# Two blocks built without GpSimd's drain at their end: an attention and mixture-of-experts kernel

**Profile.** How to read it: one execution, slowest core, us unless ns; L and a number is a source line. 1 busy time by engine, 2 the same in 40 slices (tenths; PEclk the granted TensorE clock), 3 DMA queues, 4 the chain that set the end, 5 groups by cost and what they waited for, 6 DMA issues and landing times. The chain is left out here.

```text
span 927.9 us, 19863 instructions
## 1 busy us (share of the span) xinstructions
PE 840.3 (91%) x5492; PEld 755.1 (81%) x5493; DVE 566.7 (61%) x1330; ACT 383.8 (41%) x929; POOL 385.6 (42%) x464
## 2 busy tenths in 40 slices
PE   7899879999622899999999999999999999999993
PEld 6677657777521899999999999999999999999982
DVE  1356778788540765775585577558557657755551
ACT  0133456676320443534444444443435444444440
POOL 1012177777770233533363353336335335333333
PEclk9999989899655999999999999999999999999996
DMA  9503022332354144325224322522432533223222
GB/s 345 220 1 127 24 104 106 136 118 108 127 156 160 56 91 93 47 46 136 47 46 112 70 46 46 136 46 46 101 81 46 125 57 47 46 47 47 46 35 23
DMA packets 51271, 81.18 MB, mean 87 GB/s; under 512 B 5184, under 2 KB 43040, under 8 KB 50592
## 3 DMA queue, kind: packets, MB, share of 16 engines
q0 software_dynamic: 19584, 26.67, 17.2%
q1 hardware_dynamic: 30256, 52.87, 17.1%
q10 hardware_dynamic: 1392, 1.19, 0.5%
HBM read 45.32 MB, written 35.38 MB: 87 GB/s over the span
## 5 line engine op out<-in xcount | busy, mean ns | idle before, releaser
L1344 PE MATMUL bank<-w2hl,hh 128*128 128x512 f32 x800 | 286.1, 399 | 3.5 <-DVE y L1281 3.5
L1169 POOL DMA_INDIRECT out<-y,meta_i x104 | 168.5, 1620 | 263.2 <-DVE y L1288 241.1
L1329 PE MATMUL bank<-xh,w1h 128*128 128x256 f32 (+1 forms) x832 | 235.2, 283 | 6.5 <-issue 4.9
L1329 PE MATMUL bank<-xl,w1h 128*128 128x256 f32 (+1 forms) x832 | 236.3, 284 | 0.0
L1329 PE MATMUL bank<-xh,w1l 128*128 128x256 f32 (+1 forms) x832 | 235.6, 283 | 0.0
L1220 ACT ACTIVATE hid<-bank,b_s 128x256 f32<-128x256 f32 (+1 forms) x416 | 170.7, 463 | 137.6 <-PE bank L1329 124.1
L1346 PE MATMUL bank<-w2hl,hl 128*128 128x256 f32 x800 | 224.5, 281 | 0.0
L1344 PEld LDWEIGHTS bank<-w2hl,hh 128*128 128x128 f32 x800 | 151.1, 189 | 36.8 <-issue 2.7
L1329 PEld LDWEIGHTS bank<-xh,w1h 128*128 128x128 f32 x832 | 159.3, 191 | 10.2 <-issue 8.4
L1252 DVE TENSOR_TENSOR xl<-bank,xh 128x512 fp32r<-128x512 f32 x53 | 36.6, 691 | 201.7 <-ACT xh L1201 201.4
L1329 PEld LDWEIGHTS bank<-xh,w1l 128*128 128x128 f32 x832 | 158.2, 190 | 0.0
(11 more groups left out here) (151 smaller groups left out, 1054.1 us busy)
## 6 DMA issues: line engine op xcount, KB each, us to landing
raw<-in_w SPq DMA_DIRECT2D x16, 1024.0 KB, 7.4
xe<-expert_lists SPq DMA_DIRECT2D x53, 265.0 KB, 2.8
out<-h_all SPq DMA_DIRECT2D x12, 512.0 KB
h_all<-in_txt SPq DMA_DIRECT2D x1, 4096.0 KB, 27.7
px<-in_xp SPq DMA_DIRECT2D x2, 1536.0 KB, 12.8
out<-y,meta_i POOLq DMA_INDIRECT x104, 3.8
px<-in_xp SPq DMA_DIRECT2D x2, 768.0 KB, 9.6
raw<-in_xp SPq DMA_DIRECT2D x1, 1536.0 KB, 17.4
```

Source lines behind the costliest of these rows:

```text
L1169: nc.gpsimd.indirect_dma_start(out=out, out_offset=bass.IndirectOffsetOnAxis(ap=meta_i[:, s:s + 1], axis=0), in_=y[:, s, :], in_offset=Non ...
L1329: last = nc.tensor.matmul(bank_s[c // 2][:, TILE * (c % 2):TILE * (c % 2) + n], w[:, d, P * c:P * c + P], x[:, d, 0:n], start=(d == 0 and ...
L1344: nc.tensor.matmul(bank_y[s][:], hh[:, c, P * s:P * s + P], w2hl[k][:, c, :], start=(c == 0), stop=False)
```

**Starting point.**

| of the kernel before | value |
|---|---|
| median of 3 runs | 931.0 us (930.14 to 933.76) |
| the profiled execution's own time | 929.98 us |
| span of its profile | 927.9 us |
| TensorE matmul busy | 840.3 us (91% of the span) |
| VectorE, ScalarE, GpSimd busy | 566.7, 383.8, 385.6 us |
| matmul busy from 240 to 300 us | 21.06 of 60 us, granted clock 0.50 |
| matmul busy from 300 to 350 us | 47.20 of 50 us, granted clock 0.95 |

**Reference program.**

```python
h = _L0_tok_ref(x, tok_W, tok_b, pos_emb)            # patches @ W.T + b + pos
h = jnp.concatenate([h, txt], axis=1)                # (128, 48, 256)
h = h + _L0_attn_ref(_layernorm(h), ...)             # cumsum over tokens, rank-64 products
h = h + _L0_ffn_ref(_layernorm(h), ...)
def _L0_ffn_ref(x, W_gate, W1, b1, W2, b2):
    gate = jnp.einsum('bsd,de->bse', x, W_gate)
    kth = jax.lax.top_k(gate, K)[0][..., -1:]        # K = 2 of E = 8
    mask = jax.nn.softmax(jnp.where(gate >= kth, gate, -jnp.inf), axis=-1)
    h = jax.nn.relu(jnp.einsum('bsd,edh->bseh', x, W1) + b1)
    y = jnp.einsum('bseh,ehd->bsed', h, W2) + b2
    return (y * mask[..., None]).mean(axis=-2)
```

**Patch.** Both blocks are opened with `no_gpsimd_drain=True`. As the language defines it, a block's end is an all-engine barrier, before which GpSimd drains its engine that generates DMA descriptors. With the argument that drain is left out, the other engines retire with a plain drain, and the barrier is made of semaphores only. No instruction inside either block differs. The program's own waits stay: GpSimd waits for all its scatters in the first block (`scattered`), SyncE and ScalarE for their padding rows (`pads_out`).

```diff
@@ attention
-        block = st.enter_context(nc.Block())
+        block = st.enter_context(nc.Block(no_gpsimd_drain=True))
```

**Forecast.** The prediction took the second block's first list load, awaited by TensorE, as the path. Two drains of 4.4 us give at most 8.8 us, counted as 8: 931.0 - 8 = 923.0 us, 917.5 to 929 in 8 of 10 cases.

**Effect.** The edit saved 1.6% of the run time.

| | before | after |
|---|---|---|
| median | 930.57 us (4 runs, 929.26 to 933.76) | 915.72 us (4 runs, 914.95 to 916.83) |
| the profiled execution's own time | 929.98 us | 914.95 us |
| its span | 927.9 us | 912.4 us |

The ratio of after to before is 0.9836, with a 95% interval from 0.9808 to 0.9864: the kernel became 14.85 us faster by the medians. The same instructions run in both blocks, in the same order on each engine.

The account below looks back on a forecast made before the run.

Parts of the forecast that it names:

- the length of GpSimd's drain: At each block's end, the drain before the barrier was taken as 4.4 us, 8.8 us at most for both.
- the path: Between the blocks, TensorE idles 31.46 us awaiting the first list load; moving that load moves all 630 us behind it.
- 2 us stay for the barrier: At each block's end, the barrier that remains was estimated at 2 us of the 6.4 us.
- the bound of the second end: From the last instruction, 921.54 us, to the span's end, 927.9 us: drain and barrier together at most about 6.4 us.
- 11.1 us of silence: Between the blocks, from about 281.2 us to the list load's issue at 292.36 us, no engine computes and no byte moves.
- the closing of the execution: After the span, part of the second end's gain may return, so 8 us were counted instead of 8.8 us.
- The rival: At the block ends, drains of about 1 us each and unloaded code costing 3 us more: 932 us; no separate chance given.

**Why the prediction was right in direction and wrong in size.**

The forecast was 923.0 us, 917.5 to 929, that is, 8 us off 931.0 us; 915.72 us was measured, 14.85 us less than before. The direction and the place were right, one term of the sum, the length of GpSimd's drain, was too small.

- *Nothing but the two block ends changes, and the second block's first load, of list rows, is the path.* Right. The load came 7.96 us earlier after the first block's last scatter, and TensorE's wait for it fell from 31.46 to 23.52 us.
- *The drain takes 4.4 us, once at each end, since drain and barrier share at most the 6.4 us behind the last instruction, of which 2 us stay for the barrier; 8.8 us at most.* This is the step that failed, in two ways. The barrier was over-sized: of the 6.4 us at the second end the drain alone took 6.24 us, and 0.2 us are left for barrier and closing once it is gone. And the bound of the second end was carried over to the first, where the drain took 7.92 us, more than the 6.4 us that were to bound it with the barrier. So the drains were worth 14.15 us in place of 8.8. The estimate had split a silent stretch by assumption, where the trace before had the split: the view of the line at which the block ends lists GpSimd's drains with 7917 and 6237 ns.
- *Between the end of the transfers at 281.2 us and the load's issue lie 11.1 us of silence.* They were 10.4 us, since bytes still moved until close to 282.0 us; the sum didn't use this length. The trace divides it into 2.0 us until GpSimd's drain began at 284.0, 7.92 us of drain, 0.2 us of barrier and 0.3 us to the issue.
- *Part of the second end's gain may return in the closing of the execution.* Only a little, if at all. With the second end's drain removed alone the kernel took 923.04 us against 930.67 us; by the interval that is a gain of 5.7 to 8.9 us, which holds the whole 6.24 us. The time outside the span was 2.1 us in the profiled execution before and 1.8 to 2.6 us in the four executions after.
- *The rival: drains of about 1 us each, and a start that meets unloaded code and costs 3 us more.* Neither happened. The drains took 7.92 and 6.24 us, and no run here shows a start that costs 3 us. In the kernel before, SyncE issued its first load 0.3 us after it passed the barrier (292.1 to 292.36), and in the changed one as well (283.6 to 283.94); from there to the first matmul it was 2.88 and 2.97 us.

The main cause of the faster time is the removal of two GpSimd instructions that every engine waited for: drains of 7.92 and 6.24 us, 14.15 us together, of the 14.85 us by which the median fell. With only the first drain put back by hand, and the new barrier kept, the kernel took 925.32 us instead of 915.72, and the list load was again 15.81 us behind the last scatter, so at the first end it is the drain and not the form of the barrier. At the second end no run separates the two; there the trace shows the drain's end at 927.7 us and the span's at 927.9. With a drain of 7.92 us set behind the first barrier, instead of ahead of it, the kernel took 917.43 us, and from the list load to the end it was 628.9 us against 628.5 us without it, so it is the waiting of all engines for it and not its existence. What stays open is the remaining 0.7 us of the medians, which is within their uncertainty.

The Trainium skill, page "Perfetto Trace Analysis", section "Sequencer-only Instruction (DRAIN, etc)", says that the row of such an instruction covers its execution alone, without the wait for a semaphore ahead of it. By that the 7917 ns are the drain's own time; the trace agrees, since the list load moved by 7.96 us when it went.

**What to carry to other kernels.**

A stretch in which no engine is busy and no byte moves isn't to be divided by assumption: ask the trace for the line that ends the block, where the sequencers' drains and semaphores stand with their durations, and see which engine arrives last. If the program waits for its own transfers by semaphores anyway, as here for every scatter, a drain ahead of a barrier that all engines meet, on the engine that arrives there last, adds its whole length to the time, as the 7.92 us did here; behind the barrier, mostly in the shadow of a load, the same drain added nothing that could be told apart. Size each such end from its own rows, not from the other end.

**What the runs showed of the hardware.**

A drain of GpSimd took long although its transfers had landed: it began at 284.0 us, when the DMA engines had moved nothing since 282.0 us and GpSimd's last data instruction had ended at 278.03 us, and still took 7.92 us. In the first block its length went with the number of indirect DMAs that GpSimd had issued since the last drain: 0.04 us right behind another drain, 1.65 us after 16, 3.32 and 3.60 us after 40, and 7917 ns, to the nanosecond, in five kernels after 96. The other engines' drains lasted as long as their own work still ran: at the same end VectorE's took 3.34 us and ended at 273.4 us, 0.1 us behind VectorE's last instruction, and SyncE's and ScalarE's, with nothing left to wait for, took 7 and 8 ns. The Trainium skill, page "DMA: Bandwidth & Descriptors", section "SWDGE vs HWDGE vs iDMA", says that the descriptors of GpSimd's DMAs are computed by software on its cores and put into rings. A drain that walks over what has been queued since the last one would fit the first block's lengths, but no run here shows what the drain does.

The count isn't the whole rule. The second block's 104 accumulating stores went with 6.24 us, 60 ns each, and where no drain stood at the first end, so that 200 DMAs had gone before, the drain at the second end took 6.57 us and not twice as much. Why the second end's drain is shorter for each DMA, and why it hardly grows with the first block's, wasn't tried and stays open.
